# A six-phase decoder kernel: new instruction orders for the self attentions, transfers dealt anew to two queues

**Trace summary.** The page is one execution under the profiler, slowest core; times in us unless marked ns, Lnnn a source line. Parts: engine busy times, 40 slices in busy tenths (PEclk is TensorE's granted clock), DMA queues, the critical chain, the costliest instruction groups (busy, mean ns, idle before and its releaser), DMA issues. The chain is left out here.

```text
span 3417.9 us, 71787 instructions
## 1 busy us (share of the span) xinstructions
PE 2878.8 (84%) x21120; PEld 1678.6 (49%) x21120; DVE 2199.5 (64%) x5591; ACT 1723.4 (50%) x3446; POOL 1115.2 (33%) x1890
## 2 busy tenths in 40 slices
PE   4777777999769999999568788786999969999997
PEld 2444444555422222222134444443555548888886
DVE  4666676887566666666455555653778756666764
ACT  2222224666458888888534444443666633333332
POOL 4333334666410000000165555552666610000000
PEclk9888888999879999999778877876999989999999
DMA  4333333333256555566254454542333310000001
GB/s 91 54 48 54 47 56 78 99 105 96 72 112 117 117 114 115 115 120 123 58 68 62 63 61 59 62 60 45 100 100 100 101 52 1 0 0 0 0 0 50
DMA packets 238119, 237.15 MB, mean 69 GB/s; under 512 B 158285, under 2 KB 204879, under 8 KB 233651
## 3 DMA queue, kind: packets, MB, share of 16 engines
q1 hardware_dynamic: 187315, 161.35, 24.5%
q0 software_dynamic: 50688, 74.36, 11.5%
HBM read 84.65 MB, written 8.39 MB: 27 GB/s over the span
## 5 line engine op out<-in xcount | busy, mean ns | idle before, releaser
L1094 ACT ACTIVATE f_act_out<-f_hid 128x512 f32<-128x512 f32 x1024 | 528.9, 613 | 129.0 <-PE f_hid L1272 128.0
L505 ACT ACTIVATE c_probs<-c_bank 120x512 f32<-120x512 f32 x512 | 303.5, 596 | 143.4 <-PE c_bank L849 134.4
L668 DVE TENSOR_REDUCE c_negmax<-c_bank 128x4 f32<-128x480 f32 x512 | 333.9, 654 | 57.3 <-PE c_bank L836 53.0
L1478 ACT ACTIVATE f_silu<-f_bank 128x512 f32<-128x512 f32 x256 | 151.6, 598 | 350.8 <-PE f_bank L1605 350.7
L668 DVE TENSOR_REDUCE a_negmax<-a_bank 128x4 f32<-128x512 f32 x256 | 175.4, 686 | 226.4 <-PE a_bank L836 222.7
L1148 DVE SCALAR_TENSOR_TENSOR f_prod<-f_exp,f_b,f_spread 128x512 f32<-128x512 f32 x256 | 188.9, 750 | 201.0 <-PE f_exp L1280 186.0
L861 PE MATMUL a_bank<-a_probs,a_v_ext 128*32 128x128 f32 x4096 | 258.2, 342 | 64.8 <-ACT a_outT L446 52.3
L1280 PE MATMUL f_exp<-f_act_out,f_w 128*32 128x512 f32 x2048 | 291.5, 643 | 0.7 <-DVE f_prod L1148 0.6
L849 PE MATMUL a_bank<-stacks_q_blocks,stacks_k_stack 96*128 96x512 f32 (+1 forms) x512 | 271.7, 533 | 22.9 <-issue 9.3
L1272 PE MATMUL f_hid<-f_h_stack,f_w 50*128 50x512 f32 x1024 | 241.1, 503 | 55.2 <-ACT f_act_out L1094 54.7
L505 ACT ACTIVATE a_probs<-a_bank 128x512 f32<-128x512 f32 x256 | 154.0, 601 | 242.2 <-PE a_bank L849 241.0
(11 more groups left out here) (230 smaller groups left out, 5874.5 us busy)
## 6 DMA issues: line engine op xcount, KB each, us to landing
f_spread<-f_scratch SPq DMA_DIRECT2D x256, 256.0 KB, 8.3
stacks_k_stack<-c_k_parts POOLq DMA_DIRECT2D x192, 120.0 KB, 3.2
stacks_q_blocks<-a_q_parts SPq DMA_DIRECT2D x512, 32.0 KB
stacks_q_blocks<-c_q_parts POOLq DMA_DIRECT2D x512, 32.0 KB, 2.5
stacks_k_stack<-a_k_parts POOLq DMA_DIRECT2D x96, 128.0 KB, 4.2
f_h_stack<-f_h_parts SPq DMA_DIRECT2D x96, 128.0 KB, 14.0
stacks_q_blocks<-a_q_parts POOLq DMA_DIRECT2D x256, 32.0 KB, 4.5
stacks_q_hi<-c_q_parts SPq DMA_DIRECT2D x64, 128.0 KB
```

Source lines behind the costliest of these rows:

```text
L505: act.activation(probs[:keys, n, :], scoreT_ps[n % 2][:keys, :], ACT.Exp, scale=scale).then_inc(probs_ready, 1)
L668: dve.tensor_reduce(out=negmax[:, B.ring, :].rearrange("p (j q) -> p j q", j=4)[:, :, g * G + b], in_=score_ps[n % 2][:, 0:4 * keys].rearr ...
L1094: act.activation(act_out[:, k % 16, :], hid_ps[:, k % HID_BANKS, :], ACT.Gelu).then_inc(act_ready, 1)
```

**Timings so far.**

| what | value |
|---|---|
| median of 3 runs | 3421.53 us (3418.21 to 3422.27) |
| the profiled execution: time, span | 3419.62 us, 3417.9 us |
| TensorE matmuls busy | 2878.8 us, 84% |
| VectorE, ScalarE, GpSimd busy | 64%, 50%, 33% |
| mean granted TensorE clock | 0.891 |

**Reference program.**

```python
# phase a0, "linear":  phi = elu(.) + 1;  A = tril(phi_q @ phi_k.T)
#   y = (A @ v) / (A.sum(-1) + 1e-6);   x = x + y @ Wp.T + bp
# phases c0 "cross", c1 "weighted": softmax attention of 128 queries over 120 context rows
# phase a1, "scrambled": q, k, v = (xn @ w.T + b).reshape(b, h, t, d)   (no transpose),
#   rotated, softmax(q k.T / sqrt(8)) v;   x = x + o @ wo.T + bo
# phases f0, f1: mixtures of experts
```

**Modification.** Each kind of phase gets a table of its own, with 50 slots to a step, and transfers get places in the lists of SyncE and GpSimd too. The cross phases keep their order of computation but deal their transfers otherwise. In the linear phase the two copies of `attendedT` and the copy of v go from VectorE to ScalarE, and the small term of the denominators, which was an addition on VectorE for each sequence, becomes the bias of ScalarE's copy out of the `values` bank. `maxima` in the scrambled phase moves from SyncE to GpSimd, its values from GpSimd to SyncE. The `place_...` functions are otherwise as before, taking the engine as an argument.

```diff
+SLOTS = 50
+PLACES = {
+    "linear": {
+        "pe": {"values": [109, 111, 114, 117, 122, 124, 150, 152], "scoresT": [101, 104, 105, 108, 110, 113, 116, 121], "attT0": 153,
+                "qk": 6, "y0": 157, "outT1": 162, "xnT": -35, "attT1": 168, "y1": 169, "v": 20, "outT0": 123},
+        "act": {"features": 50, "lnT": 1, "attT1": 202, "take0": 153, "v": 54, "high": 55, "attT0": 156, "take1": 157, "rstd": -42},
+        "dve": {"out0": 150, "stats": -49, "exp": [102, 104, 105, 107, 109, 112, 114, 115], "low": 53, "y0": 156, "norm": -42, "out1": 160,
+                "features": 11, "y1": 163},
+        "sp": {"low": 0, "high0": -49},
+        "pool": {"bias": -50, "values": -49, "high1": -48, "keys": -47},
+        "banks": [[('k', 0), ('xnT', -1)], [('q', 0), ('v', 0)]],
+    },
+    "cross": {
...
+        "sp": {"keys": 50, "max_q": 1, "max_k": 2, "maxima": 53, "ctx": -96},
+        "pool": {"low": 0, "high1": 1, "values": 2, "bias": -47, "high0": 4},
...
+    "scrambled": {
+        "pe": {"scoresT": [111, 114, 117, 120, 124, 128, 133, 150], "scores": [29, 34, 51, 55, 57, 62, 65, 68], "qk": 2,
+                "values": [119, 121, 126, 130, 153, 156, 158, 163], "outT0": 154, "attT0": 159, "v": 10, "y0": 166, "outT1": 172,
+                "vback": 73, "maxT": 75, "attT1": 177, "xnT": -19, "y1": 182},
...
+        "sp": {"key_part2": 0, "key_part0": 1, "max_k": -48, "high0": 3, "values": -46},
+        "pool": {"bias": 50, "maxima": 51, "low": 2, "max_q": -47, "high1": 4, "key_part1": 5},
+        "banks": [[('k', 0), ('vback', 1), ('xnT', -1)], [('q', 0), ('v', 0), ('maxT', 1)]],
+    },
+}
...
+        def take_attended(eng, s, b):
+            eng.wait_ge(attT_mm, s.count(2, b + 1))
+            need(eng, y_mm, s.count(2, b - 1))
+            if eng is nc.scalar:
+                eng.activation(attendedT[:, b, :], post[:, 0:SEQ], ACT.Copy).then_inc(attT_ready, 1)
+            else:
+                eng.tensor_copy(attendedT[:, b, :], post[:, 0:SEQ]).then_inc(attT_ready, 1)
...
-                    act.activation(dst, src, ACT.Copy).then_inc(outT_ready, 1)
+                    act.activation(dst, src, ACT.Identity, bias=total_eps[:] if linear else const["zero"][:]).then_inc(outT_ready, 1)
...
+                def take_values_out(t):
+                    act.wait_ge(v_mm, t.count(1, 1))
+                    need(act, v_ready, t.count(1, -1))
+                    act.activation(v_raw[:keys, t.ring], misc[bank_of["v"]][:keys, 0:G * EMB].rearrange("p (b e) -> p b e", b=G), ACT.Copy).then_inc(vraw_ready, 1)
...
-                    if linear:
-                        dve.tensor_scalar(den[:, b, :], total, const["eps_den"][:], None, ALU.add).then_inc(den_ready, 1)
-                        dve.wait_ge(den_ready, s.count(2, b + 1))
-                        total = den[:, b, :]
```

More of the change, by code:

```diff
@@ L70 @@
 ALL_PHASES = ("a0", "c0", "f0", "a1", "c1", "f1")
+SLOTS = 50
+PLACES = {
+    "linear": {
[3 rows of a table added]
+        "dve": {"out0": 150, "stats": -49, "exp": [102, 104, 105, 107, 109, 112, 114, 115], "low": 53, "y0": 156, "norm": -42, "out1": 160,
[5 more added lines that the diff above has]
+    "cross": {
+        "pe": {"y1": 200, "scores": [51, 54, 58, 61, 64, 68, 71, 75], "scoresT": [113, 116, 119, 122, 126, 128, 132, 152], "xnT": 3,
+                "values": [120, 124, 127, 130, 155, 159, 162, 165], "outT0": 156, "qk": 7, "attT0": 160, "y0": 167, "outT1": 173,
+                "attT1": 179, "maxT": 81, "v": 33},
+        "act": {"exp": [108, 110, 111, 112, 113, 150, 153, 156], "maxT": 101, "take0": 152, "rstd": -46, "lnT": 5, "high": 7, "take1": 159},
+        "dve": {"max": [50, 52, 54, 56, 58, 60, 61, 63], "v": 51, "out0": 153, "attT0": 155, "low": 7, "y0": 159, "out1": 162, "norm": -36,
+                "attT1": 165, "stats": -84, "y1": 167},
+        "sp": {"keys": 50, "max_q": 1, "max_k": 2, "maxima": 53, "ctx": -96},
+        "pool": {"low": 0, "high1": 1, "values": 2, "bias": -47, "high0": 4},
+        "banks": [[('q', 0), ('v', 0)], [('xnT', 0), ('k', 0), ('maxT', 1)]],
+    },
[3 more added lines that the diff above has]
+                "vback": 73, "maxT": 75, "attT1": 177, "xnT": -19, "y1": 182},
+        "act": {"exp": [108, 110, 111, 112, 115, 150, 155, 157], "take0": 151, "lnT": 2, "rstd": -47, "high": 4, "attT0": 156, "take1": 159,
+                "group_q": 13, "maxT": 64, "attT1": 166},
+        "dve": {"max": [50, 53, 55, 58, 60, 61, 63, 65], "y1": 201, "stats": -48, "group_k": 104, "out0": 156, "low": 7, "v": 9,
+                "group_v": 62, "y0": 164, "spread": 66, "out1": 167, "norm": -32, "vback": 69},
+        "sp": {"key_part2": 0, "key_part0": 1, "max_k": -48, "high0": 3, "values": -46},
+        "pool": {"bias": 50, "maxima": 51, "low": 2, "max_q": -47, "high1": 4, "key_part1": 5},
+        "banks": [[('k', 0), ('vback', 1), ('xnT', -1)], [('q', 0), ('v', 0), ('maxT', 1)]],
+    },
+}
@@ L91, in attention_phase @@
     steps_n = BATCH // G
[L93 to L98, removed]
+    places = PLACES["cross" if cross else kind]
+    PE_AT, ACT_AT, DVE_AT, SP_AT, POOL_AT, turns_of_bank = (places[n] for n in ("pe", "act", "dve", "sp", "pool", "banks"))
     bank_of = {name: n for n, turns in enumerate(turns_of_bank) for name, _ in turns}
-    n_max, n_sp, n_pool, n_shift = (4, 8, 4, 4) if scrambled else (5, 8, 7, 1) if linear else (5, 4, 11, 1)
+    n_shift = 4 if scrambled else 1
     ctx = ExitStack()
@@ L148, in attention_phase, with wait_landed @@
         qhi_ready, qlo_ready, khi_ready, klo_ready = sem("qhi_ready"), sem("qlo_ready"), sem("khi_ready"), sem("klo_ready")
-        stack_high, stack_low = sem2("stack_high"), sem2("stack_low")
+        transfers = {"stack": {"high0": 4, "high1": 4, "low": 4, "keys": 3}, "max": {"max_q": 1, "max_k": 4},
+                     "key_parts": {"key_part0": 4, "key_part1": 4, "key_part2": 4}}
+        if scrambled:
+            transfers["max"] = {"max_k": 4}
+        per_queue = {use: {queue.engine: sum(n for name, n in sizes.items() if name in at) for queue, at in ((nc.sync, SP_AT), (nc.gpsimd, POOL_AT))}
+                     for use, sizes in transfers.items()}
+        landed = {use: {queue: sem2(f"{use}_{n}") for n, (queue, count) in enumerate(counts.items()) if count} for use, counts in per_queue.items()}
+        def wait_landed(eng, use, s, uses):
+            for queue, sems in landed[use].items():
+                need(eng, sems[s.ring], s.half(16 * per_queue[use][queue], uses))
         scoresT_mm, probs_ready, values_mm = sem("scoresT_mm"), sem("probs_ready"), sem("values_mm")
-        ones_made, outT_ready, out_mm, den_ready, recip_ready = sem("ones_made"), sem("outT_ready"), sem("out_mm"), sem("den_ready"), sem("recip_ready")
+        ones_made, outT_ready, out_mm, eps_made, recip_ready = sem("ones_made"), sem("outT_ready"), sem("out_mm"), sem("eps_made"), sem("recip_ready")
         attended_ready, attT_mm, attT_ready = sem("attended_ready"), sem("attT_mm"), sem("attT_ready")
@@ L234, in pass_waits, with old_stacks_used @@
             eng.sem_inc(passed[eng.engine], 1)
+        def take_attended(eng, s, b):
[5 more added lines that the diff above has]
+                eng.tensor_copy(attendedT[:, b, :], post[:, 0:SEQ]).then_inc(attT_ready, 1)
+        def old_stacks_used(eng, s):
+            need(eng, scoresT_mm, s.back(1).count(8, 0))
+            pass_waits(eng)
@@ new lines, in place_maxima @@
+        def place_maxima(eng, s):
+            eng.wait_ge(maxT_ready, s.count(1, 1))
+            pass_waits(eng)
+            old_stacks_used(eng, s)
+            if scrambled:
+                for j in range(4):
+                    eng.dma_start(raw_words(q_blocks[s.ring][96:97, j, :]), raw_words(negmaxT[:, s.ring, 32 * G * j:32 * G * (j + 1)])).then_inc(shift_in[s.ring], 16)
+            else:
+                eng.dma_start(raw_words(q_blocks[s.ring][96:97, :, :]), raw_words(negmaxT[:, s.ring, :])).then_inc(shift_in[s.ring], 16)
@@ new lines, in place_high_queries, with place_low_queries @@
+        def place_high_queries(eng, s, rep):
+            old_stacks_used(eng, s)
+            eng.wait_ge(qhi_ready, s.count(1, 1))
+            pass_waits(eng)
+            for j in range(4):
+                at = 32 * rep + 8 * j
+                eng.dma_start(raw_words(q_blocks[s.ring][at:at + 8, j, :]), rows_of(q_parts, s.ring, 0, j)).then_inc(landed["stack"][eng.engine][s.ring], 16)
+        def place_low_queries(eng, s):
+            old_stacks_used(eng, s)
+            eng.wait_ge(qlo_ready, s.count(1, 1))
+            pass_waits(eng)
+            for j in range(4):
+                eng.dma_start(raw_words(q_blocks[s.ring][64 + 8 * j:72 + 8 * j, j, :]), rows_of(q_parts, s.ring, 1, j)).then_inc(landed["stack"][eng.engine][s.ring], 16)
@@ new lines, in place_keys, with place_key_part @@
+        def place_keys(eng, s):
+            r = s.ring
+            old_stacks_used(eng, s)
+            eng.wait_ge(khi_ready, s.count(1, 1))
```

(193 more changed lines are left out.)

96 lines of the change are left out of this document (11 added, 85 removed).

**After the run.** New time over old: 0.9387, so faster.

| | before | after |
|---|---|---|
| median (lowest to highest, 4 runs each) | 3421.9 us (3418.21 to 3425.05) | 3208.91 us (3192.75 to 3236.89) |
| ratio, 95% interval | | 0.9387 (0.9318 to 0.9455) |
| the profiled execution: time, span | 3419.62, 3417.9 us | 3203.01, 3201.3 us |
| linear self attention | 498.4 us | 354.2 us |
| cross attentions, first and second | 393.6, 394.7 us | 402.4, 401.7 us |

A forecast was written before the change was run, and what follows sets the result against it. The prediction took the self attentions to be bound by in-order engines waiting for one another, none full. Gains of 100 and 105 us, nothing for cross, sum to about -205, cut to -190: 3230 us, 8 in 10 between 3120 and 3340.

The forecast's parts named there:

- the two that were named: Self attentions: TensorE waits 1.35 us a step before the first's output projection, 1.6 us for the second's keys of the maxima.
- The reading that engines waited for one another and none was full: Both self attentions: in-order engines wait for one another; TensorE busy 75.00 and 78.27 per 100 us, against 97.71 in cross.
- The wait named in the linear phase: First self attention: TensorE waits 1.35 us a step before the output projection, for VectorE's 286 ns copy queued behind other work.
- 100 us for the linear phase: First self attention: steps fall from 15.2 to about 12 us, so 32 x 3.2 = 100 us less.
- 105 us for the scrambled phase: Second self attention: steps fall from 19.8 to about 16.5 us, so 32 x 3.3 = 105 us less.
- SyncE's issues ahead of these keys: Second self attention: SyncE's queue had 24 issues a step ahead of the keys, GpSimd 16; now 20 and 20.
- Nothing for the cross attentions: Cross attentions: only their transfers change; with TensorE at 97.71 of 100 busy, no change in time expected.
- strongest way to the other side: Key transfers on SyncE's queue delay cross attentions 2 us in each of 64 steps, new orders trade waits: 3550 us; slower 0.11.
- 15 us off for filling and draining: Whole kernel: the summed gain of about -205 us was cut to -190 for filling and draining.

**Why the prediction was right.**

Forecast were 3230 us, a faster kernel by reordering, and the measured 3208.91 us lies in the range of 3120 to 3340. The main cause is the new order of instructions in the two self attentions, in the scrambled one together with its deal of transfers (which queue issues each, and where in its list): the linear phase went from 498.4 to 354.2 us, the scrambled one from 674.7 to 584.0, and the two cross attentions gave 15.8 us back. The direction and the reading were right; that the sum came so close is partly luck, for the linear phase gained 44.2 us more than forecast, the scrambled one 14.3 less, and the waits that went are mostly not the two that were named.

- **The reading that engines waited for one another and none was full: right for the linear phase, and shown.** With the new order, and all work that had been given to ScalarE put back on VectorE, the phase took 393.1 us: 105.3 of the 144.2 us are the order's, with its deal (the old deal put back under the new order cost 6.9 us here, 361.1). With only the work moved and the old order kept it took 451.1. The two parts nearly add (105.3 + 47.3 against 144.2).
- **The wait named in the linear phase: right as a wait, wrong in its cure.** TensorE stood 1.35 us a step before the output projection, for a copy of `attendedT` behind other VectorE work, and the forecast put much on moving the copy to ScalarE. With the copy moved and the old order kept the wait was 1.18 us, for ScalarE's list had another wait ahead of the copy. With the new order and the copy on VectorE it was 0.38. So the place in the list counted, not the engine. Beside it the new order ended two waits that the forecast did not name, 1.2 us a step before `values` and 0.9 before `transpose_out`.
- **100 us for the linear phase: mis-sized, it was 144.2.** Steps of 12 us were expected and 10.2 came. TensorE's work, 11.4 us a step at a granted clock of 0.83, became 92% of 10.2 = 9.4 us at 0.98 to 1.00. Of the 5.0 us that a step lost (15.2 to 10.2), 2.0 are the same matmuls run faster and 3.0 are waits. The forecast named the clock but left most of it out of the 12 us. The Trainium skill (TensorE: Matmul & The Clock Gate, Part 1: The HAM clock gate) says that the gate knows two rates, 1.2 and 2.4 GHz; the trace's stretches at 1.00 fit the upper, and means like 0.83 a mixture.
- **105 us for the scrambled phase: near in size (90.7), wrong in two of its reasons.** The first: TensorE's 1.6 us a step for the keys of the maxima were to go. The wait for the keys went, but the same matmuls still wait 1.6 us, now for the queries of the maxima and for VectorE. Of the 2.7 us that a step lost (19.8 to 17.1), 1.8 are waits, mostly those before `values` and before the maxima are transposed (0.9 and 0.7), and 1.0 are the same matmuls run faster (15.9 to 14.9 us, at 0.78 and 0.85). The second: SyncE's issues ahead of these keys, 24 to 20 a step (the 24 hold the keys' own four), were counted as a gain. Moving four of them to GpSimd in the kernel before brought 10.9 us only. New order with the old deal took 792.8 us, old order with the new deal 852.5, both worse than the 674.7 of old with old; only new with new took 584.0. With the new order and the old queues but fitting places it was 651.8. So the deal is no saving of its own: it is part of the order, and in the one fitting sequence tried the places brought more (141.0 us) than the queues did after them (67.8).
- **Nothing for the cross attentions: wrong by 15.8 us.** The keys' transfers now stand on SyncE's queue ahead of those for the maxima, and TensorE waits for the latter. In 440 to 740 us after the change:

```profile
PE c_bank L856 <- DMA stacks_k_blocks<-c_k_parts: 15.2, 14, 1.5
```

With the whole old deal put back the two phases took 394.0 and 397.2 us instead of 402.4 and 401.7. The forecast's strongest way to the other side named this mechanism at 2 us a step; it was 15.8 / 64 = 0.25. The share of time that the DMA engines are busy rose too, from 0.36 to 0.65 in stretches of 100 us that moved as much (100 and 97 GB/s); no run parts this from the place in the queue.
- **15 us off for filling and draining: not needed.** The phases' own times already hold them.

Open: the phases' times are of one profiled execution each, and runs after the change spread over 44 us. With the moved work back on VectorE they spread over 42 (3217.16 to 3259.29), but over 5 to 11 us in the kernels whose scrambled phase alone, or with it the cross and linear deals, was altered, and over 18 where only the linear phase of the kernel before was. So the spread probably sits in the scrambled phase at its shortest, where the granted clock was 0.82 in one stretch of 100 us and 0.90 in another. Whether the copies of `attendedT` are worse on ScalarE there (584.0 us, against 561.3 with them on VectorE, one profile each) was not settled.

**What to carry to other kernels.**

Where every engine runs an in-order list, the places of the transfers are part of the schedule: change computation and transfers together, since half of a good change can be worse than none, as in the scrambled phase here. A less busy engine helps only if the work gets a place in its list where nothing ahead of it waits. Read the granted clock beside the busy share, for either can move without the other: with the work alone moved TensorE stayed 76% busy and the clock rose from 0.83 to 0.89, and with four transfers moved in the kernel before TensorE was busy 84% instead of 80% of the scrambled stretch while the clock went from 0.78 to 0.77. Before calling a queue full, look at what it waits for inside its list.

**What the runs showed of the hardware.**

VectorE's two feature operations of a step, both inputs in SBUF, take 0.75 us together, and about twice that when GpSimd's addition of the bias, 0.75 us, runs meanwhile. The changed kernel puts them side by side. Its timeline (start and duration in us), first a usual step, then one without the meeting:

```profile
201.69 1.61 DVE L638 SCALAR_TENSOR_TENSOR a_feat<-a_feat 128x256 f32<-128x256 f32 x2
201.92 0.75 POOL L421 TENSOR_TENSOR x_sb<-x_sb,a_bo 128x256 f32 x1
...
232.08 0.75 DVE L638 SCALAR_TENSOR_TENSOR a_feat<-a_feat 128x256 f32<-128x256 f32 x2
```

Of 21 steps looked at, the 19 that overlap took 1.35 to 1.62 us and the 2 that do not 0.75. The Trainium skill (GPSIMD Engine Reference, 1. Specifications) says that GpSimd shares its SBUF interfaces with VectorE and contends with instructions that have two SBUF inputs; the trace agrees. With the old deal put back the addition stands elsewhere, and in 120 to 340 us the two do not stretch each other:

```profile
L638 DVE SCALAR_TENSOR_TENSOR a_feat<-a_feat 128x256 f32<-128x256 f32 x42 | 16.3, 430 | 0.0
```

The linear phase was no shorter there, 361.1 us against 354.2, but its other transfers had moved too. No run tried what moving the addition alone would bring.
